# The first pair's score stacks by selection matmuls and PSUM copies in place of transfers

### Which function is being tuned?

```python
# x, ctx: (64, 64, 256) float32: batch, channel, position; 8 heads of 8 dimensions
def attention(x, c):                  # called with layernorm(x), ctx
    q, k, v = proj(Wq, bq, x), proj(Wk, bk, c), proj(Wv, bv, c)
    q, k = rope(q, 4), rope(k, 4)     # first 4 dimensions of each head are rotated
    scores = einsum('bhqd,bhkd->bhqk', q, k) / sqrt(8)
    out = einsum('bhqk,bhkd->bhqd', softmax(scores), v)
    return proj(Wo, bo, out)

x = x + attention(layernorm(x), ctx)
h = layernorm(x)
# mx_linear quantises activations and weights to small floats, one scale per block of 32
inter = silu(mx_linear(h, w_gate)) * mx_linear(h, w_up)      # 256 -> 1024
x = x + mx_linear(inter, w_down)                             # 1024 -> 256
```

### What was edited?

The first pair (p = 0) no longer moves its parts by transfers. Two arrays of zeros and ones are built at the start (`own_dims`, `selection`; GpSimd clears, VectorE sums the identity, ScalarE copies nine times). For each batch and half of it, TensorE multiplies the parts of each tile by a selection matrix, which accumulates the 96 rows of the stack in PSUM, and ScalarE copies them to `q_stack` and `k_stack`. The first pair's projections and rotation are done for K and then for Q, each on half the width, and all parts are written once, by VectorE.

For all pairs, the maxima's parts are cut without rounding: the upper 16 bits of a float32 are the part, read in place, and `rest` is the subtraction of it. So two subtractions are left of two roundings and two subtractions on GpSimd for each batch.

VectorE clears two q stacks in place of four. All of `AT` is new (303 steps in place of 298), so the weights' stages, too, stand elsewhere in the order; the loads of the weights are issued after the other pairs' inputs.

```diff
-NM = ("maximum", "rest", "high", "middle", "low")
+NM = ("maximum", "rest", "low")
...
-        def load_first_tiles(eng, b, tiles):
-
-            eng.wait_ge(s_clear, 1)
-            wait_parts(eng, 0)
-            for tile in tiles:
-                loaded = s_tile[TILES * b + tile]
-                at = TILE_ROWS * tile + 2 * HD * b
-                for hh in range(2):
-                    eng.dma_start(q_stack[HEAD_ROWS * hh:HEAD_ROWS * (hh + 1), b, hh, tile, :],
-                                  parts[at + HD * hh:at + HD * (hh + 1), 0, 0:PRODUCTS, :]).then_inc(loaded, 16)
-                eng.dma_start(k_stack[0:STACK_ROWS, b, tile, :],
-                              parts[at:at + 2 * HD, 0, PRODUCTS:2 * PRODUCTS, :]).then_inc(loaded, 16)
...
+            def project_first(i):
+
+                w, rotated = (K, K, Q, Q)[i], i % 2
...
+                nc.tensor.matmul(ps[:, first_bank(w) + rotated, 0:T], w_qk[:, 2 * rotated + w, :],
+                                 c_in[:, 0, :] if w == K else xn[:, 0, :], start=True, stop=True).then_inc(s_qkp, 1)
+
+            def select(b, half):
+
+                tiles = (2 * half, 2 * half + 1)
...
+                for part, to in order:
...
+                    for tile in tiles:
+                        rows = slice(TILE_ROWS * tile, TILE_ROWS * (tile + 1))
+                        own = (HIGH, MIDDLE, LOW)[part]
+                        if to is None:
+                            at, slot, done = SELECT_K, own.stop - 1, s_ksel
+                            out = ps[0:STACK_ROWS, (O_BANK, M2)[tile % 2], 0:T]
+                        else:
+                            at, slot, done = HEAD_ROWS * to, own.start, s_qsel
+                            out = ps[0:STACK_ROWS, (T_BANK, M0)[half] + tile % 2, to * T:(to + 1) * T]
+                        mm = nc.tensor.matmul(out, selection[rows, b, part, at:at + STACK_ROWS], parts[rows, 0, slot, :],
+                                              start=part == 0 and to != 1, stop=part == PARTS - 1,
+                                              skip_group_check=True)
...
+            def stack_first(b, tile):
+
+                half = tile // 2
+                act.wait_ge(s_qsel, TILES * b + tile + 1)
+                nc.scalar.copy(q_stack[0:STACK_ROWS, b, :, tile, :],
+                               ps[0:STACK_ROWS, (T_BANK, M0)[half] + tile % 2, :].rearrange("r (h t) -> r h t", h=2)
+                               ).then_inc(s_qst, 1)
+                act.wait_ge(s_ksel, TILES * b + tile + 1)
+                nc.scalar.copy(k_stack[0:STACK_ROWS, b, tile, :],
+                               ps[0:STACK_ROWS, (O_BANK, M2)[tile % 2], 0:T]).then_inc(s_kst, 1)
...
+                nc.vector.memset(q_stack[:, 2:4, :, :, :].bitcast(I32), 0).then_inc(s_clear, 1)
...
+                from_whole = nm[:, b, NM.index(whole), :]
+                nc.gpsimd.tensor_tensor(nm[:, b, NM.index(rest), :], from_whole, from_whole.bitcast(BF16)[:, 1::2],
+                                        ALU.subtract).then_inc(done, 1)
...
+            nc.gpsimd.memset(selection[:, :, :, :].bitcast(I32), 0).then_inc(s_sel0, 1)
```

More of the change, by code:

```diff
@@ L72 @@
 AT = {
[L73 to L78, removed]
+    "load_weights": (15, 16, 17, 18, 19, 21),
+    "load_inputs": (6, 9, 10, 11, 12, 14),
+    "parts_out": (60, 91, 126),
+    "stacks": (74, 79, 106, 117, 141, 158),
+    "load_max": (69, 88, 112, 134, 151, 165, 187, 200),
+    "store": (243, 277, 289, 302),
@@ L104 @@
+    "project_v": (22, 27, 148, 181),
+    "turn_max": (62, 87, 110, 139, 160, 177, 205, 222),
+    "turn_out": (136, 186, 235, 261),
+    "turn_back": (153, 194, 241, 263),
+    "project_out": (164, 215, 245, 265),
+    "turn_xq": (207, 237, 264, 271),
+    "gate_up": (212, 221, 223, 228, 242, 248, 251, 254, 266, 267, 269, 272, 273, 274, 276, 277),
+    "turn_iq": (249, 257, 268, 270, 278, 280, 290, 292),
+    "down": (262, 275, 282, 296),
+    "turn_weights": (130, 141, 188, 199, 253, 260),
     "exp": (
[3 rows of a table removed]
-    ),
@@ L109 @@
[L109 to L119, removed]
@@ L120 @@
-    "evacuate_weights": (107, 121, 175, 186, 239, 245),
[3 rows of a table added]
+    ),
+    "evacuate_qk": (30, 33, 65, 68, 70, 91),
+    "high": (45, 75, 99),
+    "middle": (53, 84, 115),
+    "evacuate_v": (26, 29, 142, 168),
+    "evacuate_max": (67, 88, 111, 133, 150, 164, 186, 200),
+    "evacuate_o": (103, 127, 149, 167, 191, 204, 221, 235),
+    "evacuate_back": (145, 179, 216, 244),
+    "evacuate_xq": (188, 213, 247, 263),
+    "gate": (192, 201, 217, 227, 252, 260, 267, 276),
+    "evacuate_iq": (225, 232, 255, 258, 278, 281, 291, 294),
@@ new lines @@
+    "cut_max": (61, 62, 84, 85, 104, 107, 122, 123, 142, 148, 154, 162, 183, 184, 196, 197),
+    "ln1_stats": (10, 21, 28, 29),
+    "ln1_moments": (14, 23, 35, 37),
+    "ln1_scales": (16, 25, 38, 44),
+    "invert": (132, 174, 216, 241),
+    "divide": (139, 177, 217, 242),
+    "residual": (153, 194, 221, 249),
+    "ln2_stats": (161, 197, 228, 251),
+    "ln2_moments": (162, 198, 229, 252),
+    "ln2_scales": (165, 199, 231, 253),
+    "x_amax": (173, 205, 234, 256),
+    "x_scaled": (176, 207, 237, 260),
@@ new lines @@
+    "x_round": (182, 210, 239, 261),
+    "x_quantise": (185, 210, 240, 262),
+    "silu": (196, 202, 220, 232, 254, 264, 271, 277),
+    "inner": (200, 208, 224, 233, 255, 267, 272, 279),
+    "inter_amax": (203, 211, 225, 235, 263, 268, 275, 281),
+    "inner_scale": (212, 215, 233, 242, 265, 270, 284, 287),
+    "inter_round": (218, 219, 238, 245, 273, 274, 286, 290),
+    "inner_quantise": (218, 226, 245, 248, 274, 276, 288, 291),
+    "finish": (244, 276, 289, 301),
+    "w_add": (65, 86, 127, 154, 169, 188),
@@ new lines @@
+    "w_round": (62, 84, 85, 111, 117, 148, 149, 163, 164, 183, 184, 209),
+    "w_anchor": (60, 62, 112, 135, 152, 172),
+    "normalise_x": (17, 26, 60, 64),
+    "rest": (49, 80, 105),
+    "low": (57, 87, 124),
+    "normalise_x2": (170, 203, 232, 254),
+    "w_scaled": (44, 52, 108, 126, 133, 138),
+    "w_subtract": (75, 99, 143, 157, 177, 191),
+    "w_quant": (112, 117, 149, 164, 198, 221),
+    "w_amax": (42, 43, 55, 60, 69, 78),
+    "w_power": (45, 46, 93, 94, 96, 97),
+    "w_inverse": (47, 48, 98, 122, 123, 124),
@@ new lines @@
+    "x_power": (175, 206, 236, 258),
+    "x_inverse": (176, 207, 237, 259),
+    "inter_power": (212, 213, 227, 240, 265, 269, 280, 283),
+    "inter_inverse": (214, 215, 230, 243, 266, 270, 282, 285),
+    "first_rotation": (20, 22, 24, 26, 27, 30, 31, 32, 33, 34, 36, 39, 40, 41),
+    "rope": (35, 38, 41, 67, 70, 73, 91, 93, 96),
+    "ln1_rstd": (16, 25, 33, 63),
+    "ln2_rstd": (169, 202, 231, 253),
+    "load_attention": (7,),
+    "load_ones": (67,),
+    "project_first": (16, 18, 20, 24),
@@ L171 @@
+    "select": (33, 37, 45, 54),
+    "select_own_dims": (15, 16, 17, 18, 19, 20, 21, 22, 23),
+    "evacuate_first": (24, 25, 27, 28),
+    "stack_first": (37, 39, 41, 43, 49, 51, 56, 58),
+    "sum_own_dims": (15,),
+    "clear": (11,),
+    "fill": (5, 7, 8, 10),
 }
-STEPS = 298
+STEPS = 303
 POOL_X = (0, 1, 2)
@@ L204, in xattn_ffn @@
         ones = sb("ones", [P, TILES * T], BF16)
+        own_dims = sb("own_dims", [P, TILE_ROWS])
+        selection = sb("selection", [P, 2, PARTS, SELECT], BF16)
         warm = sb("warm", [P, 1])
@@ L323, in xattn_ffn @@
         s_low = [sem(f"low_part{p}") for p in range(PAIRS)]
-        s_tile = [sem(f"first_tile_loaded{i}") for i in range(2 * TILES)]
+        s_own = sem("own_dims_ready")
+        s_sel0 = sem("selection_cleared")
+        s_sel = sem("selection_ready")
+        s_qsel = sem("first_q_selected")
+        s_ksel = sem("first_k_selected")
+        s_qst = sem("first_q_stacked")
+        s_kst = sem("first_k_stacked")
         s_scr = [sem(f"parts_in_scratch{p}") for p in range(1, PAIRS)]
@@ L590, in pv @@
                     pe.wait_ge(s_v, p + 1)
+                    if quad == 0:
+                        pe.wait_ge(s_kst, 2 * TILES)
                     if g == 0:
@@ new lines, in select @@
+            def select(b, half):
+                tiles = (2 * half, 2 * half + 1)
+                if b == 0 and half == 0:
+                    pe.wait_ge(s_sel, 9)
+                if half == 0:
+                    wait(pe, s_qst, TILES * (b - 1) + 2)
+                else:
+                    take(M0, M1, frees=(s_qst, TILES * b + 4))
+                if b == 0 and half == 0:
+                    take(M2, frees=(s_kst, 2 * TILES))
+                    order = [(part, to) for part in range(PARTS) for to in (0, 1, None)]
+                else:
+                    order = [(part, to) for part in range(PARTS) for to in (0, 1)]
+                    order += [(part, None) for part in range(PARTS)]
+                for part, to in order:
+                    if b == 0 and half == 0 and to == 0:
+                        pe.wait_ge((s_fhigh, s_fmid, s_low[0])[part], 2)
+                    elif to is None and part == 0:
```

(153 more changed lines are left out.)

178 lines of the change are left out of this document (69 added, 109 removed), and 24 rows, old and new, of the table AT.

### What did one profiled run look like?

How to read it: one execution, slowest core, us unless ns; L and a number is a source line. 1 busy time by engine, 2 the same in 40 slices (tenths; PEclk the granted TensorE clock), 3 DMA queues, 4 the chain that set the end, 5 groups by cost and what they waited for, 6 DMA issues and landing times.

```text
span 135.3 us, 2282 instructions; the slowest of 8 cores (132.3 to 135.3 us)
## 1 busy us (share of the span) xinstructions
PE 104.1 (77%) x704; PEld 54.2 (40%) x704; DVE 109.8 (81%) x227; ACT 81.3 (60%) x154; POOL 94.5 (70%) x111
## 2 busy tenths in 40 slices
PE   0088679423689998999989999899999949495652
PEld 0066546111156334346533575443444523152330
DVE  5706997949897899699999898988969967999921
ACT  4023460940086889989979978889799621514120
POOL 7510379886999989999989885999777795155000
PEclk9999999955555999999999999999999995868655
DMA  4799404779474191348330400000000010001001
GB/s 107 154 322 255 140 7 85 185 220 208 97 246 127 27 202 43 95 126 171 62 113 0 116 8 0 0 8 4 0 2 7 0 39 0 0 0 39 12 32 39
DMA packets 13075, 11.16 MB, mean 82 GB/s; under 512 B 1531, under 2 KB 11387, under 8 KB 13063
## 3 DMA queue, kind: packets, MB, share of 16 engines
q1 hardware_dynamic: 12023, 10.61, 30.1%
q10 hardware_dynamic: 1040, 0.40, 1.5%
HBM read 7.21 MB, written 2.88 MB: 75 GB/s over the span
## 4 chain that ended last, share of the span: by engine, by line
PE 43%; DVE 24%; POOL 9%; issue 8%; ACT 7%; DMA 5%; ACTq 3%; DVEq 0%; POOLq 0%
DVE nm L888 10%; PE ps L610 8%; PE ps L594 8%; PE ps L568 7%; PE ps L582 6%; PE ps L670 5%; DMA k_stack<-parts_sb 5%; PE ps L688 3%; DVE q_stack L1049 3%; ACTq L457 2%; ACT probs L740 2%; ACT iq_t L776 2%; DVE w_am L1025 2%; PE ps L639 2%; POOL y L411 2%
## 5 line engine op out<-in xcount | busy, mean ns | idle before, releaser
L888 DVE TENSOR_REDUCE nm<-ps 128x2 f32<-128x512 f32 x64 | 40.9, 683 | 7.0 <-PE ps L568 6.7
L740 ACT ACTIVATE probs<-ps 128x512 f32<-128x512 f32 x64 | 36.1, 598 | 4.4 <-PE ps L582 2.9
L568 PE MATMUL ps<-k_stack,q_stack 96*128 96x256 bf16 x128 | 25.7, 299 | 7.6 <-DMA k_stack<-parts_sb 4.2
L582 PE MATMUL ps<-q_stack,k_stack 99*128 99x512 bf16 x64 | 22.8, 399 | 0.8 <-ACT probs L740 0.7
L568 PEld LDWEIGHTS ps<-k_stack,q_stack 96*128 96x128 bf16 x128 | 10.0, 103 | 22.4 <-DVE nm L888 7.9
L594 PE MATMUL ps<-probs,v_sb 128*32 128x256 f32 x256 | 18.0, 386 | 0.0
L610 PE MATMUL ps<-xn,w_attn_sb 128*128 128x256 f32 x16 | 8.9, 662 | 9.2 <-POOL xn L1129 9.2
L1217 POOL TENSOR_TENSOR w_r<-w_raw,w_anchor 128x1024 bf16<-128x1024 f32 x6 | 12.8, 2125 | 0.0
L1222 POOL TENSOR_TENSOR w_q<-w_r,w_pow 128x1024 bf16<-128x1024 bf16 x6 | 11.4, 1912 | 0.5 <-DVE w_r L1046 0.5
L1208 POOL TENSOR_TENSOR w_raw<-w_raw,w_inv 128x1024 f32<-128x1024 f32 x6 | 11.6, 1941 | 0.0
L803 ACT CAST parts_sb<-qk 128x768 bf16<-128x768 f32 (+1 forms) x8 | 5.8, 775 | 8.2 <-POOL qk L1159 6.9
(11 more groups left out here) (98 smaller groups left out, 215.8 us busy)
## 6 DMA issues: line engine op xcount, KB each, us to landing
parts_scratch<-parts_sb SPq DMA_DIRECT2D x12, 192.0 KB, 3.6
q_stack<-parts_scratch SPq DMA_DIRECT2D x12, 96.0 KB
k_stack<-parts_scratch SPq DMA_DIRECT2D x6, 192.0 KB
w_raw<-in_w_gate SPq DMA_DIRECT2D x2, 512.0 KB, 6.9
w_raw<-in_w_up SPq DMA_DIRECT2D x2, 512.0 KB, 6.7
w_raw<-in_w_down SPq DMA_DIRECT2D x2, 512.0 KB, 6.0
x_in<-in_x SPq DMA_DIRECT2D x4, 128.0 KB, 6.2
c_in<-in_ctx SPq DMA_DIRECT2D x4, 128.0 KB, 5.9
```

The lines of the kernel that those rows point to most:

```text
L568: mm = nc.tensor.matmul(ps[:, S_BANK + hh, qt * T:(qt + 1) * T], q_stack[0:STACK_ROWS, slot, hh, tile, qt * P:(qt + 1) * P], k_stack[0:STA ...
L582: nc.tensor.matmul(ps[:, T_BANK + kt, :], k_stack[0:SHIFT_ROWS, slot, tile, kt * P:(kt + 1) * P], q_stack[0:SHIFT_ROWS, slot, :, tile, :], ...
L740: nc.scalar.activation(probs[:, (n // 4) % 2, (n // 2) % 2, n % 2, :], ps[:, T_BANK + n % 2, :], ACT.Exp, scale=HD ** -0.5).then_inc(s_exp, 1)
L888: nc.vector.tensor_reduce(nm[:, b, NM.index("maximum"), at:at + NQ], ps[:, S_BANK + n % 2, :].rearrange("p (q k) -> p q k", q=NQ), AX.X, A ...
```

### How long did it take before?

| | before |
|---|---|
| median of 3 runs | 136.71 us (136.55 to 137.09) |
| span of the profiled execution, slowest core | 135.3 us |
| spans of the 8 cores | 132.3 to 135.3 us |
| TensorE busy | 104.1 us (77%), 704 matmuls |
| VectorE (DVE) busy | 109.8 us (81%) |
| ScalarE (ACT) busy | 81.3 us (60%) |
| GpSimd (POOL) busy | 94.5 us (70%) |
| mean granted TensorE clock, slowest core | 0.877 |

### Did it help?

Slower: a run takes 0.62% more time than it did.

The changed kernel takes 137.5 us (median of 14 runs, 136.83 to 139.11), the kernel before 136.68 us (14 runs, 135.78 to 137.37). The ratio is 1.0062, 95% interval 1.0037 to 1.0087: 0.85 us slower, where 3.9 us less had been forecast.

A forecast was written before the change was run, and what follows sets the result against it. Waiting was taken to bound the kernel where the change acts, total work later. The last maximum about 7.5 us earlier, minus about 4 lost, gave 3.5 to 4 us less: 132.8 us, range 129.5 to 137.0.

The forecast's parts named there:

- The transfers go and the first scores come at about 19.5 us: First pair: parts near 16 us, then 3 us of selection and copy; first scores near 19.5 us instead of 22.90.
- Eight tiles at 1.46 us each bring the last maximum of the first pair near 32 us, 7.5 us earlier: First pair's maxima: at 1.46 us per tile from first scores, the last ends near 32 us, not 39.7.
- A set of 18 selections: TensorE, first pair's stacks: one set costs at most 4.1 us, probably about half.
- About 5 us of weight work must follow the maxima, and half the lead is lost to it: VectorE: some 5 us of weight work between first pair's maxima moves to the full middle; about 4 of 7.5 us lost.
- GpSimd has less to do and no longer competes: GpSimd loses its sixteen roundings of the maxima, 6.9 us, and no longer competes.
- The tail is unchanged: End of the kernel: the change neither shortens nor lengthens it.
- The strongest way to the other side: the new order puts weight work where it holds up the first gate or the second pair's stacks, while TensorE's clock stays at half: Early stretch: misplaced weight work, and half clock doubling the selections, would end the kernel at 138.5 us; slower given 0.15.

### Why was the prediction wrong?

The forecast was 132.8 us (129.5 to 137.0), 3.9 us less than before; measured were 137.5 us against 136.68, a ratio of 1.0062.

**The main cause of the measured outcome** is a collision of VectorE with GpSimd in the middle of the changed kernel, in the stage where VectorE sets the pace. It needs the new stacks and the new order together: with the old transfers in the new order the same two operations last at most 0.69 and 0.45 us, with the new stacks in the old order 1.08 and 0.67. An operation on 128x32 integers, which needs 0.17 us, lasts 2.11 us at 45.05 us, and a clip of 128x1024 bf16 elements, which needs 0.42, lasts 2.13 us at 55.07 us; each stood beside a long weight operation of GpSimd that had begun just before it, and ended 0.04 and 0.28 us after that one. Both lie on the chain that ended last. With two waits added on GpSimd, so that the short operations go first, nothing else changed, they took 0.17 and 0.42 us and the kernel 135.38 us, a ratio to before of 0.989 (0.9855 to 0.9925); with the two moved a few maxima back it took 135.29 us, 0.9877 (0.9841 to 0.9914). The collision thus costs 2.4 to 2.5 us by the ratios (2.1 to 2.2 by the medians of the times) and turns a faster kernel into a slower one. The page "SBUF — State Buffer" of the Trainium skill, section "Who interferes with whom", says that a VectorE operation in a mode that uses both of its ports and a GpSimd operation exclude each other, and that the later one fully blocks. The traces agree: the first operation's end at 47.16 us is 0.04 us after GpSimd's, and reversing which of the two came first took the whole wait away. The section also says that a VectorE reduction never contends on this chip. The trace agrees: a reduction of weights from 36.15 to 37.36 us lay wholly beside a GpSimd subtraction (35.36 to 37.48 us) and took 1.21 us, as the other five did.

With the collision gone by the two waits the kernel is 1.5 us (1.1%) faster than before, and not the 3.9 us of the forecast. The rest of the difference, about 2.4 us, is not the collision's: the lead at the sixteenth maximum, forecast at 7.5 us, was nothing, and this is the first of the steps below that failed.

The steps of the prediction, one by one:

- *The transfers go and the first scores come at about 19.5 us.* Right in kind and better than said: parts at 15.07 us (16 forecast), first scores at 17.70 us, where the kernel before had them at 22.90.
- *Eight tiles at 1.46 us each bring the last maximum of the first pair near 32 us, 7.5 us earlier.* This is the step that failed first. The sixteenth maximum came at 38.0 us in the median of the cores, as before (the 39.7 us from which the 7.5 were counted is that of the slowest core). The sum took the rate of the maxima alone and left out what shares their engines. A set of 18 selections had been priced about right, at half of 4.1 us, but only one set was in the sum. Two of the four stood between the scores, and they took 2.15 us each at a granted clock of 0.50, the 1.2 GHz level, with ScalarE's copies and TensorE's scores behind them; 24 had taken 1.43 us at full clock just before. With only the low part's selections left in, a third of them, in a kernel already free of the collision, the eighth maximum came 2.0 us and the sixteenth 2.5 us sooner, and the kernel took 132.43 us in place of 135.29. Second, from the eighth to the sixteenth maximum went 11.2 us, where 8.5 went before: VectorE has 5.3 us of weight work there (three reductions of 1.21 us, an addition of 1.22, a clip of 0.42) and TensorE has the third and fourth pairs' projections. This second part is read from the timeline alone; no run took it out.
- *About 5 us of weight work must follow the maxima, and half the lead is lost to it.* Wrong in its place: the new order has not less but more of it between the maxima, 6.5 us from the first to the sixteenth where the kernel before had 3.8 (slowest cores), so that it ate the lead before the middle began. And what lead there is at the sixteenth maximum is not halved later: the 2.5 us gained there by leaving selections out were 2.8 us at the last exponential and 2.9 us in the median time.
- *GpSimd has less to do and no longer competes.* Less it has: 88.0 us busy in place of 94.5. That it no longer competes is the step whose failure made the kernel slower. What counts is not how much GpSimd works but which of its long operations is running when VectorE wants a short one: what VectorE's operations lasted beyond the median of their line and shape adds up to 8.2 us in the changed kernel, 5.4 before, and 4.5 with two operations moved (medians of the eight cores). The cut of the maxima alone, in the kernel before, made GpSimd's work 5.9 us less and the kernel not faster (1.0029, 1.0006 to 1.0052).
- *The tail is unchanged.* It became shorter. From the last maximum to the end of the span a core took 47.8 us before and 45.2 in the changed kernel (medians). This comes from the new order and not from the stacks: the new stacks in the old order took 47.7 us there, the old transfers in the new order 45.7. The kernel freed of the collision is 0.5 us behind the kernel before at its last maximum and 1.8 us ahead at the end, so the whole of its gain is made in a part that was forecast to give nothing.
- *The strongest way to the other side: the new order puts weight work where it holds up the first gate or the second pair's stacks, while TensorE's clock stays at half.* The clock did stand at half under two of the sets of selections. The main cause was weight work on VectorE, but by its lengthening and not by its place alone, and it held up the maxima, not the first gate or the stacks. That the 138.5 us given for this case lies near the measured 137.5 is luck: no sum led to it, and its cause was another.

What stays open: how much of the remaining loss is the weight work between the ninth and the sixteenth maximum and how much the third and fourth pairs' projections; how much of it comes from the clock, which stood at 0.50 in 20 to 30 us where the kernel before was granted 0.85; and which stages of the new order make the tail shorter. The stacks put into the old order gave 1.0115, but there the selections waited for the second pair's projections until 18.88 us with the parts complete at 14.69, so this run says little. The old transfers in the new order gave 1.048: selections, rotation in halves and cheaper cut together bring 4.2% in this order, and 6.0% once the collision is gone (against 0.9877).

### What carries over to other kernels?

When an order of work is changed, look in the trace for the same instruction with a duration several times its minimum: a short VectorE operation that lasts as long as the GpSimd operation beside it is a wait that the profile counts as busy time. A wait on the other engine, of a few tenths of a microsecond, can take it away more cheaply than a new order. And when a wait for a transfer is replaced by work, price the work at the clock that is granted in that stretch, and count what else the engines have to do between the steps of the chain; a rate read from a few undisturbed steps is only the lower bound. Compare two kernels at marks along the whole span: here the loss was made before the last maximum and part of it was given back behind it, which the total time does not show.

### What did the runs show of the hardware?

- The whole of such a wait is booked as VectorE's duration: 2.11 us for an operation of 0.17 us, with no idle time before it. VectorE's busy time went from 111.3 us in the changed kernel to 108.2 us with the two waits added and 107.6 us with the two operations moved (medians of the eight cores), with the same 234 operations.
- A VectorE addition of two SBUF tensors (128x1024 float32) was lengthened less, from 1.21 to 1.78 us, where it began 1.2 us after a GpSimd product of 128x1024 elements.
- The delay of GpSimd by 0.29 and 0.52 us cost nothing that could be measured, since it had 1.7 us idle (waiting for the maxima) between the two.
- TensorE's granted clock was 0.89 in 10 to 20 us of the changed kernel, with TensorE busy 8.29 us of the 10, and 0.50, the 1.2 GHz level, in 20 to 30 us, with TensorE busy 8.82. The kernel before was granted 1.00 in 10 to 20 us, busy 7.53, and 0.85 in 20 to 30 us, busy 5.76. The changed kernel thus kept TensorE busier in both stretches and lost the full clock sooner.
